# Projection weights multiplied into the convolution weights, with matmuls on a zeroed block ahead of the first weights

### What is the reference?

```python
q_in = linear(x, Wq_w, Wq_b).transpose(0, 2, 1)              # x: after the layer norm
Q3 = conv1d(q_in, convq_w, convq_b, (1, 1))                  # 3 taps, zero padding
Q_cat = jnp.concatenate([q_in, Q3], axis=1).transpose(0, 2, 1)
Q = linear(Q_cat, qproj_w, qproj_b)                          # K in the same way
tau = sigmoid(conv1d(gelu(conv1d(x_conv, tau1_w, tau1_b, (1, 1), groups=D)), tau2_w, tau2_b, (0, 0)))
delta = sigmoid(conv1d(gelu(conv1d(x_conv, del1_w, del1_b, (1, 1), groups=D)), del2_w, del2_b, (0, 0)))
scores = jnp.einsum('bhqd,bhkd->bhqk', Q, K) / sqrt(DK)
scores = scores * tau[..., None] + delta[:, :, None, :]
```

### What was edited?

Before the first weights have come, TensorE multiplies a zeroed bf16 block with itself 16 times, 512 columns each. The middle tap gets its addend by a matmul with the identity. Wq and Wk are transposed on TensorE and multiplied into the three taps (`compose`), so that Q and K come straight from the transposed x. The input biases go into `foldb`; at the first and last token of each block, where the zero padding meets no bias, a matmul of 4 columns with the negated bias takes the share of the missing tap away. ScalarE makes the copies that VectorE made, and its fills of the key rows are spread out. The order of tau's matmuls, the gelus and the splitting of queries and keys changes as shown.

The core of the diff:

```diff
             pe.wait_ge(ld_f, 16)
...
-            for n, (conv_w, proj, bias) in enumerate((("cq", "qp2T", "cqb"), ("ck", "kp2T", "ckb"))):
...
+            def keep_running(times):
+
+                for _ in range(times):
+                    mm(bank[7][:, :], zeros[:, 0:P], zeros[:, :])
+
+            pe.wait_ge(zeros_ready, 1)
+            keep_running(16)
...
+            def fold(n, conv_w, proj, added):
+
                 for k in range(3):
                     c0 = cols_a[conv_w][0] + P * k
-                    mm(bank[2 + n][:, P * k:P * k + P], pa[:, c0:c0 + P], A(proj))
-                mm(bank[4][:, n:n + 1], A(proj), A(bias)).then_inc(folded, 1)
+                    last = mm(bank[2 + n][:, P * k:P * k + P], pa[:, c0:c0 + P], A(proj), True, k != 1)
+                    if k == 1:
+                        last = mm(bank[2 + n][:, P:2 * P], ident, A(added), False, True)
+                last.then_inc(folded, 1)
+
+            def compose(n):
+
+                pe.wait_ge(fold_copied, n + 1)
+                mm(bank[5 + n][:, 0:3 * P], natural[:, n, :], folds[n][:, :, :].rearrange("p k o -> p (k o)"))\
+                    .then_inc(composed, 1)
+
+            def sum_bias(n, proj, conv_bias, bias):
+
+                mm(bank[4][:, n:n + 1], A(proj), A(conv_bias), True, False)
+                for k in range(3):
+                    last = mm(bank[4][:, n:n + 1], folds[n][:, k, :], A(bias), False, k == 2)
+                last.then_inc(bias_summed, 1)
+
+            def convolve(n, weights, c, out):
+
+                for k in range(3):
+                    mm(out[:, :], weights[:, k, :], half(xnT, c, k), k == 0, k == 2)
+                edges = out[:, :].rearrange("p (b t) -> p b t", b=4)
+                for k, t in ((0, 0), (2, P - 1)):
+                    last = pe.matmul(edges[:, :, t:t + 1], folds[n][:, k, :],
+                                     negbias[:, n:n + 1].unsqueeze(2).broadcast_to([P, 4, 1]), start=False, stop=True,
+                                     skip_group_check=True)
+                return last
+
+            fold(0, "cq", "qp2T", "qp1T")
+            pe.wait_ge(ld_a, 16)
+            for n, w in enumerate(("wqT", "wkT")):
+                last = pe.transpose(bank[0][:, P * n:P * n + P], A(w), ident)
+            last.then_inc(natural_done, 1)
+            fold(1, "ck", "kp2T", "kp1T")
+            pe.wait_ge(natural_copied, 1)
+            compose(0)
+            sum_bias(0, "qp2T", "cqb", "bq")
+            turn_inputs(0, 0, bank[0])
+            compose(1)
+            sum_bias(1, "kp2T", "ckb", "bk")
+            turn_inputs(0, 1, bank[1])
...
             for c in range(2):
-                turn_inputs(0, c, bank[c])
...
-                mm(bank[5 + c][:, :], A("wqT"), half(xnT, c)).then_inc(in_done, 1)
-            for c in range(2):
-                mm(bank[7 - 7 * c][:, :], A("wkT"), half(xnT, c)).then_inc(in_done, 1)
...
+                convolve(0, convq, c, bank[5 + c]).then_inc(q_done, 1)
...
+            convolve(1, convk, 0, bank[7]).then_inc(k_done, 1)
+            time_scales()
+            convolve(1, convk, 1, bank[0]).then_inc(k_done, 1)
...
+            fill_keys(0)
+            copy_fold(0)
+            act.wait_ge(natural_done, 1)
+            act.activation(natural[:, :, :].rearrange("p n i -> p (n i)"), bank[0][:, 0:2 * P], ACT.Copy)\
+                .then_inc(natural_copied, 1)
+            copy_fold(1)
+            copy_composed(0, convq)
             copy_inputs(0, 0, 0)
+            copy_composed(1, convk)
             copy_inputs(0, 1, 1)
...
             first_tap(0, 0, "tau1", "tau1b")
-            biased(qin, 0, "bq", (5, 6))
             first_tap(0, 1, "tau1", "tau1b")
+            fill_keys(1)
+            fill_keys(2)
             first_tap(1, 0, "del1", "del1b")
-            biased(kin, 1, "bk", (7, 0))
-            first_tap(1, 1, "del1", "del1b")
             for r in range(2):
                 act.wait_ge(conv_done, r + 1)
                 act.activation(conv[:, r, :, :], conv[:, r, :, :], ACT.Gelu).then_inc(gelu_done, 1)
+            first_tap(1, 1, "del1", "del1b")
+            fill_keys(3)
...
+            act.wait_ge(bias_folded, 2)
+            high_queries(0)
+            high_queries(1)
             act.wait_ge(k_done, 1)
-            act.wait_ge(fold_copied, 4)
             high_keys(0, 0, 7, foldb[:, 1:2])
-            high_queries(0)
             act.wait_ge(k_done, 2)
             high_keys(0, 1, 0, foldb[:, 1:2])
-            high_queries(1)
...
+            low_queries(0, 0)
             low_keys(0, 0, 7, foldb[:, 1:2])
-            low_queries(0, 0)
+            low_queries(0, 1)
             low_keys(0, 1, 0, foldb[:, 1:2])
-            low_queries(0, 1)
```

More of the change, by code:

```diff
@@ L98, in decoder_layer @@
         oT = sb("oT", [P, G, P])
-        foldq = oT[:, 0:3, :]
+        convq = oT[:, 0:3, :]
+        folds = [t[:, :, :].rearrange("p b t -> p (b t)")[:, 0:3 * P].rearrange("p (k o) -> p k o", k=3) for t in (qin, kin)]
+        natural = qin[:, :, :].rearrange("p b t -> p (b t)")[:, 4 * P:6 * P].rearrange("p (n i) -> p n i", n=2)
+        negbias = sb("negbias", [P, 2])
         foldb = sb("foldb", [P, 2])
@@ L104, in decoder_layer @@
         edelta = sb("edelta", [P, B, H])
+        zeros = conv[:, 3, 4:6, :].rearrange("p b t -> p (b t)").bitcast(BF16)
         qc = sb("qc", [P, B, P])
@@ L129, in decoder_layer @@
         early = vs[1][:, :, :, :].rearrange("p b h d -> p (b h d)")
-        foldk = early[:, 0:3 * P].rearrange("p (k o) -> p k o", k=3)
+        convk = early[:, 0:3 * P].rearrange("p (k o) -> p k o", k=3)
         tau2r = early[:, 3 * P:5 * P].rearrange("p (r h d) -> p r h d", r=2, h=H)
@@ L181, in decoder_layer @@
         warmed = sem("warmed")
+        zeros_ready = sem("zeros_ready")
         pads_ready = sem("pads_ready")
@@ L189, in decoder_layer @@
         fold_copied = sem("fold_copied")
-        in_done = sem("in_done")
-        in_copied = sem("in_copied")
+        natural_done = sem("natural_done")
+        natural_copied = sem("natural_copied")
+        composed = sem("composed")
+        compose_copied = sem("compose_copied")
+        bias_summed = sem("bias_summed")
+        bias_folded = sem("bias_folded")
+        bias_negated = sem("bias_negated")
         v_done = sem("v_done")
@@ L491, in _ @@
                 for k in range(3):
                     c0 = cols_a[conv_w][0] + P * k
-                    mm(bank[2 + n][:, P * k:P * k + P], pa[:, c0:c0 + P], A(proj))
-                mm(bank[4][:, n:n + 1], A(proj), A(bias)).then_inc(folded, 1)
-            for c in range(2):
-                turn_inputs(0, c, bank[c])
-            pe.wait_ge(ld_a, 16)
+                    last = mm(bank[2 + n][:, P * k:P * k + P], pa[:, c0:c0 + P], A(proj), True, k != 1)
+                    if k == 1:
+                        last = mm(bank[2 + n][:, P:2 * P], ident, A(added), False, True)
@@ new lines, in _, with time_scales @@
+            turn_inputs(0, 1, bank[1])
+            pe.wait_ge(pads_ready, 2)
+            pe.wait_ge(bias_negated, 1)
+            for c in range(2):
+                pe.wait_ge(xT_copied, c + 1)
+                pe.wait_ge(compose_copied, c + 1)
+                convolve(0, convq, c, bank[5 + c]).then_inc(q_done, 1)
+            def time_scales():
+                pe.wait_ge(gelu_done, 2)
+                pe.wait_ge(const_ready, 1)
+                pe.wait_ge(bias_folded, 2)
+                for c in range(2):
+                    for r in range(2):
+                        last = mm(bank[3 + c][:, :], tau2r[:, r, :, :], conv[:, r, 4 * c:4 * c + 4, :], r == 0, r == 1)
+                    last.then_inc(tau_done, 1)
@@ L498, in _ @@
+            convolve(1, convk, 0, bank[7]).then_inc(k_done, 1)
+            time_scales()
+            convolve(1, convk, 1, bank[0]).then_inc(k_done, 1)
             pe.wait_ge(ld_ctx, 16)
             pe.wait_ge(ld_b, 16)
-            pe.wait_ge(pads_ready, 6)
-            for c in range(2):
-                pe.wait_ge(xT_copied, c + 1)
-                mm(bank[5 + c][:, :], A("wqT"), half(xnT, c)).then_inc(in_done, 1)
-            for c in range(2):
-                mm(bank[7 - 7 * c][:, :], A("wkT"), half(xnT, c)).then_inc(in_done, 1)
@@ L507, in _ @@
[L507 to L524, removed]
             for c in range(2):
@@ L875, in copy_inputs, with fill_keys @@
                 act.activation(half(xnT, c, 1), four(b), ACT.Copy).then_inc(xT_copied, 1)
-            act.wait_ge(pads_ready, 6)
+            act.wait_ge(pads_ready, 2)
             act.activation(warm[:, :], xnT[:, 0, 0:1], ACT.Gelu).then_inc(warmed, 1)
             act.wait_ge(keys_ready, 1)
-            for g in range(G):
+            def fill_keys(g):
                 act.activation(kst[0][:, g, 4:B, :].rearrange("p b t -> p (b t)"),
@@ L884, in _, with copy_fold, copy_composed @@
                                bias=key_rows[:, g:g + 1]).then_inc(kst_filled, 1)
+            def copy_fold(n):
```

(37 more changed lines are left out.)

### What does the profiler show before the change?

One profiled execution on the slowest core, in us unless ns is written; L12 is line 12 of the kernel. 1 busy time (PEld: TensorE's weight loads), 2 busy tenths in 40 slices (PEclk: granted clock), 3 DMA queues, 4 the chain that ended last, 5 costly groups with the idle time before them and its releaser, 6 DMA issues.

```text
span 302.3 us, 5347 instructions
## 1 busy us (share of the span) xinstructions
PE 284.5 (94%) x1675; PEld 203.1 (67%) x1675; DVE 228.2 (76%) x512; ACT 192.6 (64%) x352; POOL 184.0 (61%) x262
## 2 busy tenths in 40 slices
PE   1999999999999999899889999999999999999994
PEld 1734576666655565456665788888888888888883
DVE  3896798799859886987896559789956676676664
ACT  2797747796884566456742797766655555555552
POOL 8240062097708870985177799999975665665661
PEclk9999989999999999999999999999999999999999
DMA  7920535457577243350000637666333353344321
GB/s 260 266 44 1 192 71 150 105 125 254 102 187 136 64 104 98 87 132 10 2 1 25 203 107 223 198 200 188 129 102 137 105 173 128 124 133 134 119 62 37
DMA packets 30636, 37.18 MB, mean 123 GB/s; under 512 B 5136, under 2 KB 19856, under 8 KB 30608
## 3 DMA queue, kind: packets, MB, share of 16 engines
q1 hardware_dynamic: 30608, 36.84, 42.2%
HBM read 28.43 MB, written 3.93 MB: 107 GB/s over the span
## 4 chain that ended last, share of the span: by engine, by line
PE 83%; DVE 9%; ACT 4%; DMA 2%; issue 2%; SPq 0%; ACTq 0%; DVEq 0%
PE bank L474 57%; PE bank L813 5%; PE bank L815 5%; PE bank L814 5%; PE bank L619 2%; PE bank L594 2%; PE bank L637 2%; DMA pa<-pack_a 2%; DVE rawmax L1214 2%; PE bank L606 1%; PE bank L480 1%; ACT conv L891 1%; PE bank L642 1%; PE bank L603 1%; ACT conv L922 1%
## 5 line engine op out<-in xcount | busy, mean ns | idle before, releaser
L1779 POOL TENSOR_TENSOR qbd<-vs,qbd 128x512 fp32r<-128x512 f32 x65 | 83.7, 1291 | 33.3 <-ACT qbd L1093 33.3
L474 PE MATMUL bank<-khl,stacks 128*128 128x512 f32 x396 | 101.4, 392 | 1.9 <-DVE vs L1575 1.9
L474 PEld LDWEIGHTS bank<-khl,stacks 128*128 128x128 f32 x396 | 73.6, 188 | 18.6 <-issue 3.7
L1606 DVE TENSOR_TENSOR conv<-bank,conv 128x512 f32<-128x512 f32 x60 | 41.5, 691 | 31.4 <-ACT bank L1057 28.3
L1057 ACT ACTIVATE bank<-bank 128x512 f32<-128x512 f32 x61 | 35.5, 582 | 43.9 <-PE bank L474 43.9
L1214 DVE TENSOR_REDUCE rawmax<-bank 128x4 f32<-128x512 f32 x64 | 43.3, 684 | 9.4 <-PE bank L474 8.4
L1093 ACT ACTIVATE qbd<-vs 128x512 fp32r<-128x512 f32 x65 | 40.6, 625 | 7.1 <-DVE vs L1583 4.6
L1614 DVE TENSOR_TENSOR vs<-conv,bank 128x512 f32<-128x512 f32 x61 | 41.9, 687 | 2.1
L474 PE MATMUL bank<-stacks 128*128 128x512 f32 x96 | 41.5, 482 | 1.1 <-DVE stacks L1524 0.6
L981 ACT ACTIVATE conv<-bank 128x512 f32<-128x512 f32 x64 | 35.1, 597 | 6.4 <-PE bank L474 5.6
L1743 POOL TENSOR_TENSOR stacks<-ring,stacks 128x384 fp32r<-128x384 f32 x33 | 33.7, 1021 | 1.4
(11 more groups left out here) (227 smaller groups left out, 431.6 us busy)
## 6 DMA issues: line engine op xcount, KB each, us to landing
conv<-coefficient_rows SPq DMA_DIRECT2D x122, 128.0 KB, 2.9
ring<-w SPq DMA_DIRECT2D x33, 192.0 KB, 3.6
stacks<-stacks SPq DMA_DIRECT2D x68, 64.0 KB, 2.1
split_rows<-stacks SPq DMA_DIRECT2D x6, 256.0 KB, 2.6
stacks<-split_rows SPq DMA_DIRECT2D x16, 96.0 KB
split_rows<-khl SPq DMA_DIRECT2D x3, 512.0 KB, 4.3
stacks<-split_rows SPq DMA_DIRECT2D x8, 192.0 KB
pa<-pack_a SPq DMA_DIRECT2D x1, 706.0 KB, 5.3
```

What stands on the lines that cost most here:

```text
L474: return pe.matmul(out, lhsT, rhs, start=start, stop=stop)
L1606: dve.tensor_tensor(out, gate, spread[:, n % ROWS, :, :], ALU.mult).then_inc(gate_scaled, 1)
L1779: pool.tensor_tensor(hlo[:, n % 4, :].rearrange("p (b t) -> p b t", b=4), hx[n % 4], hhi[:, n % 4, :].bitcast(F32).rearrange("p (b t) -> p ...
```

### How fast was the old version?

| | |
|---|---|
| time, median of 3 (lowest to highest) | 303.61 us (303.39 to 304.05) |
| time of the profiled execution | 304.08 us |
| its span | 302.3 us |
| busy TensorE / VectorE / ScalarE / GpSimd | 94% / 76% / 64% / 61% of the span |
| TensorE's share of the chain that ended last | 83% |

### What happened to the run time?

The kernel now needs 0.58% more time.

The changed kernel is slower: 305.65 us (305.43 to 306.13) against 303.82 us (303.39 to 304.26), five executions each. The ratio is 1.0058, with a 95% interval of 1.0042 to 1.0074; the difference is 1.8 us. The forecast was 304.4 us and slower; the time lies in its range. The span grew from 302.3 to 303.8 us.

A forecast was written before the change was run, and what follows sets the result against it. Two nearly level paths up to the first stacking, TensorE's and the tau and delta convolution's, were taken to bound the kernel; the convolution's terms summed to 1.1 us later, taken as 0.8 us, giving 304.4 us, range 301.8 to 306.5.

The forecast's parts named there:

- Two paths run side by side and a gain on TensorE's alone is lost: Up to the first stacking at 33.20 us, TensorE's work and the tau and delta convolution were called nearly level.
- TensorE's path ends 1.7 us earlier: Before the stacking: eight instructions of 5.12 us go, about 4 us short ones and 1.3 us compositions come; 1.7 us earlier.
- The copy of x comes 1.1 us later: Transposes of x stand behind folds, compositions and bias sums; second copy of x^T near 14.0 us instead of 12.93 us.
- VectorE's taps give 0.3 us back: In the convolution of tau and delta, VectorE's taps no longer wait for each other, giving back 0.3 us.
- The new order of high and low parts costs about 0.3 us: Ahead of the stacking, high queries precede high keys; six VectorE passes wait for ScalarE once more, about 0.3 us.
- 0.8 us in sum, with nothing behind to recover it: Whole kernel: the sum is 1.1 us later with nothing behind to recover it, taken as 0.8 us.
- the slow outside case of 3 us: TensorE falls back to its first rate in the short instructions: 3 us later; no chance of its own given.
- The zero block makes the start run at the later rate: At TensorE's start, short instructions should take 0.13 us each instead of 0.22 us.

### Why the forecast had the right direction and too small a size

The main cause of the measured 1.8 us is TensorE's wait ahead of the stacking of queries and keys. The change made TensorE's own work up to there end at 30.32 us instead of 33.26 us, but the split parts that the stacking needs came 0.39 us later, so TensorE stood still for 3.26 us. The granted clock then fell to 0.50, from about 33.2 to 36.6 us, and the 16 stacking matmuls took 5.45 instead of 4.19 us. With 14 matmuls of no use in the gap, and nothing else altered, the clock stayed at 1.00, they took 4.20 us, and the time fell from 305.65 to 304.36 us (by the ratios to the kernel before, 1.0058 and 1.0028, that is 0.9 us). In the two profiled executions 1.26 us of clock and 0.38 us of later start are the 1.64 us by which the work behind the stacking starts later. The Trainium skill, "TensorE: Matmul & The Clock Gate", section "Why this matters for your kernels", warns that a long idle gap of TensorE between bursts of matmuls takes its clock back to the lower level. This trace agrees: a wait of 3.26 us, and a granted clock of 0.50 at its end. So the wait costs more than itself.

Point by point:

- *Two paths run side by side and a gain on TensorE's alone is lost.* Right. In the kernel before the chain that ended last runs on TensorE for 14.12 us from 22.70 us on; in the changed one VectorE and ScalarE carry it. TensorE's shorter path gained nothing.
- *TensorE's path ends 1.7 us earlier.* Under-sized: 33.26 to 30.32 us is 2.9 us. The forecast's own terms come to about 1.3 us only: 5.12 us of projections gone, 4 us of short instructions and 1.3 us of compositions added, and 16 instructions of the start at 0.13 instead of 0.22 us. The forecast gave it as slack without use. Each microsecond of it became a microsecond of standing still, and nothing was set down for what that does to the clock.
- *The copy of x comes 1.1 us later.* The mechanism was right, the size 0.79 us (13.72 against 12.93 us). With the second transposes ahead of the second composition this copy came 0.91 us earlier and so did the stacking, its clock stayed at 1.00, and the changed kernel took 303.31 us.
- *VectorE's taps give 0.3 us back.* Right: 0.79 us at the first tap is 0.45 us at the sigmoid's table load.
- *The new order of high and low parts costs about 0.3 us.* Mis-sized both ways. Against the kernel before, the last low keys came 0.39 us later and the table load ahead of them 0.45 us later, so nothing was lost in between. The reason is that in the kernel before they waited for TensorE's key convolution, which in the changed kernel ends 3 us earlier. That left 1.3 us open, and the new order spends it: with the old order in the changed kernel the stacking started at 32.28 instead of 33.58 us. The new order puts both high queries ahead of the high keys on ScalarE, and on VectorE the subtraction for the second half of the queries ahead of the last low keys. TensorE waits for those keys and not for that subtraction. In the kernel before the stacking starts at 33.20 us while the subtraction still runs:

```profile
32.97 0.68 DVE L1183 TENSOR_TENSOR stacks<-qc,stacks 128x512 fp32r<-128x512 f32 x1
```

- *0.8 us in sum, with nothing behind to recover it.* The start of the stacking moved by 0.38 us, half of that; the missing term is the clock, 1.26 us. So the forecast's step that failed is the one that gave TensorE's slack no price. The forecast did name a fall of the clock, but in the short instructions of the start and as the slow outside case of 3 us. There no fall was seen: eight short instructions took 1.05 us. It came where TensorE waits.
- *The zero block makes the start run at the later rate.* Right, and without it the changed kernel took 307.46 us. Alone in the kernel before it was worth nothing (ratio 1.0002): the folds were faster, but TensorE then waited 0.95 us for the normalised x, the granted clock was 0.50 from 12 to 15 us, and the projections took 5.14 us as before.

With the old order of the splits and 8 filling matmuls the change took 302.78 us, ratio 0.9974 (0.9961 to 0.9987) to the kernel before. So the multiplied weights are no loss by themselves; what costs is the wait behind them, its clock, the order of the splits that ends it, and the later transposes of x. How the gain that is left divides between the multiplied weights and the smaller moves of the change was not tried.

### What carries over to other kernels?

When a change shortens the work of an engine that waits for another at the end of the stage, write down the wait that it makes, and price the next matmuls at the lower clock. Look then at the order on the engine that is waited for: put behind what is waited for next all that is not. A few matmuls without use can be worth more than they cost, and only where they fill a wait that is on the path.

### What did the runs show of the hardware?

- Falls of the clock came behind waits of several lengths. With a wait of 3.26 us the clock fell inside the wait; with the old order of the splits it fell some 0.6 us behind the end of a wait of 1.90 us (5.55 us for the stacking); with the zero block in the kernel before it fell some 1.6 us behind the end of a wait of 0.95 us. With the earlier transposes a wait of 1.72 us was followed by no fall (4.18 us). Where between or because of what the fall comes, these runs don't settle. Nor is it the same in all executions of one kernel: with the old order one of ten had a mean granted clock of 1.000.
- The falls ahead of the stacking or in it were not of one length. In the changed kernel the clock was at 0.50 for between 3 and 4 us; without the zero block, where the stacking starts at 34.65 us, for nearly 7 us, and the stacking took 6.58 us.
- A second fall, between 42 and 47 us, stands in the profiled executions of the kernel before too (mean granted clock 0.57 from 42 to 46 us), of the changed kernel (0.67) and of the one with the gap filled (0.66); in the kernels whose stacking started at 32.67 us or earlier it is absent (1.00). The kernel before doesn't always have it: 14 of 26 executions of one series have a mean granted clock of 1.000 over the whole execution and took 303.33 us on average, the other 12 took 303.92 us. All five of the changed kernel have 0.987 to 0.989, as its profiled one with two falls. So part of the 1.8 us can be the second fall; how much was not isolated.
- The granted clock in the windows doesn't tell all of the first microseconds. It reads 1.00 between 12 and 15 us of the kernel before, where eight projection instructions took 5.12 us. With the zero block it reads 0.50 there, and the same eight took 5.14 us. By their length the kernel before ran them at that rate too, whatever the window reads.
